# Layer 3's path weights, moved from layer 3's sums into layer 1's sums and kept in memory between them

## What was changed

The product of the radial network's last rows with `M4` moves from layer 3's sums to layer 1's. In a group with an odd number, TensorE makes two products of 128 edges x 256 after the sums of every second tile, from the rows `hs[2]` that the group before has left, and VectorE multiplies each pair by a column of ones and `sh0` (`co`) on the way from PSUM to a buffer `TP`. SyncE stores `TP`, 1 MB for a group, to `paths`, in place of `hidden`. Layer 3's sums load `paths` for each group into `TW`. There the matmuls to `sum_pT`, ScalarE's scaling into `TS` and the load of `M4` are gone, the first two path products are one instruction of VectorE in place of two, and `M4` is loaded in each convolution of layer 1 instead.

```diff
-        s_rbf, s_rt, s_re, s_h, s_he, s_hid, s_keep = (ph.sem(n) for n in ("rbf", "rt", "re", "h", "he", "hid", "keep"))
+        s_rbf, s_rt, s_re, s_h, s_he, s_keep = (ph.sem(n) for n in ("rbf", "rt", "re", "h", "he", "keep"))
+        s_w4, s_wm, s_co, s_tp, s_te = (ph.sem(n) for n in ("w4", "wm", "co", "tp", "te"))
+        s_path = ph.sems_of("path", 2)
         s_g = [ph.pool_dma_sem(f"g{i}") for i in range(R)]
         W1 = ph.sb("W1", [128, B // 2 * 128])
         Wm = [ph.sb(f"Wm{j}", [128, 128]) for j in range(2)]
         rbf = ph.sb("rbf", [128, B * R3])
         rT = ph.sb("rT", [B * R3, 128])
         hs = [ph.sb(f"hs{j}", [2 * C3, B // 2 * 128]) for j in range(3)]
+        W4 = ph.sb("W4", [128, 4 * C3])
+        co = ph.sb("co", [128, NT * 2])
+        TP = ph.ring("TP", 2, [128, B * 4 * C3])
+        h3 = hdr[:].rearrange("p (t c) -> p t c", c=HB)
         G = ph.ring("G", R, [128, D])
         OH = ph.ring("OH", 2, [128, B * P])
-        pS, pR, pH = ph.ps("pS", RP), ph.ps("pR"), ph.ps("pH")
+        pS, pR, pH, pT = ph.ps("pS", RP), ph.ps("pR"), ph.ps("pH"), ph.ps("pT", 2)
...
+                def keep_paths(n):
+                    sp.wait_ge(s_te, 4 * n + 4)
+                    sp.dma_start(paths[radial[order[n]]], TP[n % 2][:]).then_inc(s_path[n % 2], 16)
+
...
+                    for to, of in ((0, 1), (1, 3), (2, 0), (3, 2)):
+                        sp.dma_start(W4[r, to * C3:(to + 1) * C3], dr3["M4"][:, of * C3:(of + 1) * C3]).then_inc(s_w4, 16)
...
-                        sp.wait_ge(s_he, 3 * n + 3)
-                        sp.dma_start(hidden[radial[g]], hs[2][:]).then_inc(s_hid, 16)
+                    if g % 2 == 1:
+                        keep_paths(order.index(g - 1))
+                if NG - 1 in radial:
+                    keep_paths(len(order) - 1)
                 if first:
                     sp.wait_ge(s_keep, 16 * NG)
-                sp.wait_ge(s_hid, 16 * len(order))
+                for j in range(2):
+                    sp.wait_ge(s_path[j], 16 * ((len(order) + 1 - j) // 2))
...
-                            act.wait_ge(s_hid, 16 * n)
+                            act.wait_ge(s_tp, 8 * n)
                         act.activation(hs[j][:], pH[0][:], ACT.Silu).then_inc(s_he, 1)
...
+                co3 = co[:].rearrange("p (t a) -> p t a", a=2)
+                v.memset(co3[:, :, 0:1], 1.0).then_inc(s_co, 1)
+                v.tensor_copy(co3[:, :, 1:2], h3[:, 0:NT, SH:SH + 1]).then_inc(s_co, 1)
+                v.wait_ge(s_w4, 128)
+                v.tensor_scalar(W4[:, C3:2 * C3], W4[:, C3:2 * C3], INV3, None, ALU.mult).then_inc(s_wm, 1)
+                v.wait_ge(s_co, 2)
+
+                def path_pair(n, j):
+                    k = radial[order[n]] * B + 2 * j
+                    v.wait_ge(s_tp, 8 * n + 2 * j + 2)
+                    if n >= 2:
+                        v.wait_ge(s_path[n % 2], 16 * (n // 2))
+                    v.tensor_tensor(TP[n % 2][:, j * 512:(j + 1) * 512].rearrange("p (t a c) -> p t a c", t=2, a=2),
+                                    pT[j % 2][:].rearrange("p (t a c) -> p t a c", t=2, a=2),
+                                    co[:, 2 * k:2 * k + 4].rearrange("p (t a) -> p t a", a=2).unsqueeze(3).to_broadcast(
+                                        [128, 2, 2, 2 * C3]), ALU.mult).then_inc(s_te, 1)
...
                         v.tensor_tensor(a, pS[k % RP][0:P, 0:D], a, ALU.add).then_inc(s_acc, 1)
+                        if g % 2 == 1 and u % 2 == 1:
+                            path_pair(order.index(g - 1), u // 2)
+                if NG - 1 in radial:
+                    for j in range(4):
+                        path_pair(len(order) - 1, j)
...
+                def path_pair(n, j):
+                    if j == 0:
+                        pe.wait_ge(s_he, 3 * n + 3)
+                    if n or j >= 2:
+                        pe.wait_ge(s_te, 4 * n + j - 1)
+                    for t in range(2 * j, 2 * j + 2):
+                        r = slice(t // 4 * C3, t // 4 * C3 + C3)
+                        c = t % 4
+                        pe.matmul(pT[j % 2][:, t % 2 * 256:t % 2 * 256 + 256], hs[2][r, c * 128:(c + 1) * 128], W4[r, :],
+                                  start=True, stop=True).then_inc(s_tp, 1)
+
                 def network(n):
...
+                pe.wait_ge(s_wm, 1)
...
                             next(steps, None)
+                            if g % 2 == 1:
+                                path_pair(order.index(g - 1), u // 2)
+                if NG - 1 in radial:
+                    for j in range(4):
+                        path_pair(len(order) - 1, j)
...
-def gnn3_sum(nc, C, hdr, blk_i, table, hidden, onehots, dr, acc):
+def gnn3_sum(nc, C, hdr, blk_i, table, paths, onehots, acc):
...
-        W4 = ph.sb("W4", [128, 4 * C3])
-        hid = ph.ring("hid", 2, [128, H * 128])
+        TW = ph.ring("TW", 2, [128, B * 4 * C3])
         OH = ph.ring("OH", 2, [128, B * P])
         G = ph.ring("G", 3, [128, B * GW])
         tmp = ph.sb("tmp", [128, B * 3 * C3])
-        TS = ph.ring("TS", 2, [128, B * 2 * C3])
         PQ = ph.ring("PQ", 2, [128, B * PW])
         M = ph.ring("M", 2, [128, B * D])
-        pT = [ph.stack.enter_context(nc.psum_tensor(f"{ph.name}_pT{i}", [128, 1024], F32)) for i in range(2)]
...
-                for h in range(2):
-                    r = slice(h * C3, (h + 1) * C3)
-                    for to, of in ((0, 1), (1, 3), (2, 0), (3, 2)):
-                        sp.dma_start(W4[r, to * C3:(to + 1) * C3], dr["M4"][:, of * C3:(of + 1) * C3]).then_inc(s_w, 16)
                 for g in range(NG):
                     if g >= 2:
-                        sp.wait_ge(s_tp, B * (g - 1))
-                    sp.dma_start(hid[g % 2][:], hidden[g]).then_inc(s_hid[g % 2], 16)
+                        sp.wait_ge(s_m, 2 * g - 2)
+                    sp.dma_start(TW[g % 2][:], paths[g]).then_inc(s_tw[g % 2], 16)
...
-                def scaled(g, half):
-
-                    act.wait_ge(s_tp, B * g + H * half + H)
-                    if g >= 2:
-                        act.wait_ge(s_m, 2 * g - 2)
-                    for t in range(half * H, half * H + H):
-                        k = g * B + t
-                        last = act.activation(rows(TS, g, 2 * C3)[:, t, :],
-                                              pT[half][:, t % H * 256 + 2 * C3:t % H * 256 + 4 * C3], ACT.Copy,
-                                              scale=hdr[:, k * HB + SH:k * HB + SH + 1])
-                    last.then_inc(s_ts, 1)
-
-                def vectors(g, half):
-
-                    act.wait_ge(s_t1, 2 * g + half + 1)
+                for g in range(NG):
+                    act.wait_ge(s_t1, g + 1)
                     if g >= 2:
                         act.wait_ge(s_mm, B * (g - 1))
-                    for t in range(half * H, half * H + H):
+                    for t in range(B):
...
-                def path_weights(g, t):
-                    half = t // H
-                    if t == 0:
-                        pe.wait_ge(s_hid[g % 2], 16 * (g // 2 + 1))
-                    if t % H == 0 and g:
-                        pe.wait_ge(s_t1, 2 * g - 1 + half)
-                        pe.wait_ge(s_ts, 2 * g - 1 + half)
-                    r = slice(half * C3, (half + 1) * C3)
-                    c = t % H
-                    pe.matmul(pT[half][:, c * 256:(c + 1) * 256], hid[g % 2][r, c * 128:(c + 1) * 128], W4[r, :],
-                              start=True, stop=True).then_inc(s_tp, 1)
...
-                        if g + 2 < NG:
-                            for w in behind[t]:
-                                path_weights(g + 2, w)
...
-                def paths(g, half):
-
-                    if half == 0:
-                        v.wait_ge(s_q, g + 1)
-                    v.wait_ge(s_ts, 2 * g + half + 1)
+                def products(g):
+                    v.wait_ge(s_q, g + 1)
+                    v.wait_ge(s_tw[g % 2], 16 * (g // 2 + 1))
                     if g >= 2:
                         v.wait_ge(s_mm, B * (g - 1))
-                    ts = slice(half * H, half * H + H)
-                    v.tensor_tensor(rows(PQ, g, PW)[:, ts, 0:2 * C3].rearrange("p t (a c) -> p t a c", a=2),
-                                    rows(G, g, GW)[:, ts, :].rearrange("p t (a c) -> p t a c", c=C3)[:, :, 0:5:4, :],
-                                    pT[half][:].rearrange("p (t a c) -> p t a c", t=H, c=C3)[:, :, 0:2, :],
+                    v.tensor_tensor(rows(PQ, g, PW)[:, :, 0:2 * C3].rearrange("p t (a c) -> p t a c", a=2),
+                                    rows(G, g, GW).rearrange("p t (a c) -> p t a c", c=C3)[:, :, 0:5:4, :],
+                                    rows(TW, g, 4 * C3)[:, :, 0:2 * C3].rearrange("p t (a c) -> p t a c", a=2),
                                     ALU.mult).then_inc(s_t1, 1)
 
                 def messages(g):
```

(49 more changed lines are left out.)

## What the kernel has to compute

```python
# layer 1, twice (W6, then W7)
h = layer_norm(x, g, bln) @ W.T
x = x + relu(segment_sum(h[row] * norm[:, None], col) + b)

# layer 3
r = silu(silu(silu(edge_rbf @ M1) @ M2) @ M3)          # (E, 64)
tpw = (r @ M4).reshape(-1, 4, C)                       # path weights, C = 64
x0, x1, sh0, sh1 = up0[snd], up1[snd], edge_sh[:, 0], edge_sh[:, 1:]
m0e = tpw[:, 0] * x0 * sh0[:, None] + tpw[:, 3] * einsum('ecx,ex->ec', x1, sh1) * inv3
m1e = tpw[:, 1][:, :, None] * x0[:, :, None] * sh1[:, None, :] + tpw[:, 2][:, :, None] * x1 * sh0[:, None, None]
msg0, msg1 = segment_sum(m0e, rcv), segment_sum(m1e, rcv)
```

## Where the time went without the edit

| | us |
|---|---|
| time, median of 3 runs | 7613.41 |
| lowest and highest run | 7577.42, 7642.78 |
| the profiled execution's own time | 7576.58 |
| its span | 7574.8 |
| layer 1's two convolutions with the stages between them, in the trace | 1914 to 3116 |
| layer 3's sums, in the trace | 6034 to 7014 |

### Profiler output for the unedited kernel

One profiled execution on the slowest core, in us unless ns is written; L12 is line 12 of the kernel. 1 busy time (PEld: TensorE's weight loads), 2 busy tenths in 40 slices (PEclk: granted clock), 3 DMA queues, 4 the chain that ended last, 5 costly groups with the idle time before them and its releaser, 6 DMA issues. The chain is left out here.

```text
span 7574.8 us, 77612 instructions
## 1 busy us (share of the span) xinstructions
PE 4525.4 (60%) x16520; PEld 2986.2 (39%) x16521; DVE 3772.9 (50%) x8912; ACT 2578.7 (34%) x7759; POOL 3268.4 (43%) x3234
## 2 busy tenths in 40 slices
PE   1003665492666577659941003775999688998366
PEld 1001443351333344336621003664777445555234
DVE  7214777106455655531227887666211455555752
ACT  1002554111444344323313553433333344444121
POOL 4777774101677377301135775775000254443000
PEclk8555666696898788769965556887899778777677
DMA  3104222221556344320012002553000133333000
GB/s 106 35 20 48 51 51 33 80 84 40 163 173 168 82 122 122 75 92 30 30 47 24 2 2 57 154 152 95 17 12 4 56 103 105 98 99 91 3 6 20
DMA packets 450159, 521.38 MB, mean 69 GB/s; under 512 B 263115, under 2 KB 337798, under 8 KB 449815
## 3 DMA queue, kind: packets, MB, share of 16 engines
q0 software_dynamic: 146816, 293.58, 15.1%
q1 hardware_dynamic: 303001, 224.17, 10.4%
HBM read 421.19 MB, written 96.14 MB: 68 GB/s over the span
## 5 line engine op out<-in xcount | busy, mean ns | idle before, releaser
L1174 POOL DMA_INDIRECT conv_G<-table,hdr x880 | 832.9, 946 | 490.5 <-issue 219.9
L2760 POOL DMA_INDIRECT sum_G<-table,hdr x440 | 482.2, 1096 | 1243.9 <-POOLq L62 770.0
L1265 PE MATMUL conv_pS<-conv_G,conv_OH 128*125 128x256 f32 x1760 | 637.6, 461 | 359.4 <-issue 195.4
L1232 DVE TENSOR_TENSOR g_acc<-conv_pS,g_acc 125x256 f32 x880 | 373.3, 424 | 509.2 <-PE conv_pS L1265 502.9
L1265 PEld LDWEIGHTS conv_pS<-conv_G,conv_OH 128*125 128x125 f32 x1760 | 310.9, 212 | 679.8 <-issue 334.7
L1201 ACT ACTIVATE conv_G<-conv_G,hdr 128x256 f32<-128x256 f32 x880 | 425.4, 504 | 418.7 <-DMA conv_G<-table,hdr 416.5
L2108 POOL DMA_INDIRECT max_G<-tscore,hdr x440 | 439.8, 999 | 230.5 <-issue 136.7
L823 POOL DMA_INDIRECT att_G<-table,hdr x440 | 467.5, 1063 | 144.3 <-issue 138.1
L2294 POOL DMA_INDIRECT sum_G<-table,hdr x440 | 436.2, 991 | 194.1 <-issue 132.5
L499 POOL DMA_INDIRECT sorted_rows<-front_pay,front_sl x416 | 415.9, 1000 | 209.2 <-issue 126.6
L1017 PE MATMUL att_pS<-att_Wt,att_OH 128*125 128x261 f32 x880 | 379.2, 588 | 159.4 <-DVE att_Wt L898 144.7
(11 more groups left out here) (533 smaller groups left out, 10333.0 us busy)
## 6 DMA issues: line engine op xcount, KB each, us to landing
sum_OH<-onehots SPq DMA_DIRECT2D x110, 500.0 KB, 3.7
onehots<-conv_OH SPq DMA_DIRECT2D x55, 500.0 KB, 3.1
exp_w<-in_L_ffn_w SPq DMA_DIRECT2D x16, 1024.0 KB
f_W<-in_L_ffn_W SPq DMA_DIRECT2D x16, 1024.0 KB
conv_G<-table,hdr POOLq DMA_INDIRECT x880, 2.8
hidden<-conv_hs SPq DMA_DIRECT2D x55, 256.0 KB, 2.7
sum_G<-table,hdr POOLq DMA_INDIRECT x880, 2.9
sum_hid<-hidden SPq DMA_DIRECT2D x55, 256.0 KB, 4.3
```

The source lines that it names most:

```text
L1174: pool.indirect_dma_start(out=G[u][:], out_offset=None, in_=table, in_offset=bass.IndirectOffsetOnAxis(ap=hdr[:, k * HB + SRC:k * HB + SRC ...
L1232: v.tensor_tensor(a, pS[k % RP][0:P, 0:D], a, ALU.add).then_inc(s_acc, 1)
L1265: pe.matmul(pS[k % RP][0:P, 0:D], OH[g % 2][:, u * P:(u + 1) * P], G[u][:], start=True, stop=True).then_inc(s_mm, 1)
L2760: pool.indirect_dma_start(out=G[g % 3][:, t * GW:t * GW + D], out_offset=None, in_=table, in_offset=bass.IndirectOffsetOnAxis(ap=hdr[:, k ...
```

## Forecast, written ahead of the run

The prediction took TensorE to bound layer 3's sums and GpSimd layer 1's; -290 us for layer 3, +80 for layer 1's products and +10 for loads gave -200, so 7410 us from 7613, range 7300 to 7530.

## On the chip

New time over old: 0.9724, so faster.

The kernel takes 7408.52 us (median of 4 runs, 7378.38 to 7418.86) against 7619.56 us before (4 runs, the three above and one more): a ratio of 0.9724, 95% interval 0.9688 to 0.9761, or 211 us less. The profiled execution took 7418.86 us, its span 7417.1 us.

The account below looks back on a forecast made before the run.

Parts of the forecast that it names:

- The total: Whole kernel: 7410 us from 7613, 7300 to 7530 in 8 of 10 cases; faster by over 1% at 0.87.
- -290 us for layer 3: Layer 3's sums: 690 us instead of 980 once the 440 path products leave TensorE, a gain of 290.
- +90 for layer 1: Layer 1's two stages: 80 us for the added products and 10 us for eight more small loads ahead of each stage.
- TensorE is the bound in layer 3's sums; each product holds 0.72 us, and a group shrinks by them.: Layer 3's sums: TensorE bounds a 17.8 us group; without products at 0.72 us each it needs 9.8 at clock 0.79.
- Then GpSimd bounds, 8 x (1.096 + 0.3) = 11.2 us, with VectorE close, and 12.5 us for the three together.: Layer 3's sums after the change: GpSimd's gathers need 11.2 us a group, VectorE 9.6 plus waits; 12.5 taken, 690 us.
- Added to layer 1: TensorE goes from 72% to about 100%; 40 us for each stage.: Layer 1's two stages: products add 5.8 us of TensorE in 20 us; a 550 us stage lengthens by 40 us.
- 10 us for eight more small loads: Ahead of each stage of layer 1: eight more small loads, put at 10 us in the sum.
- That storing 1 MB a group in layer 1 and loading it in layer 3, in place of 256 KB, fits beside the other transfers.: Layer 1's stores and layer 3's loads: 39 GB/s on 121 to 173, at DMA share 0.44 to 0.58, should fit.
- The way to the slower side: TensorE stretches layer 1's stages by a quarter (+275 us), layer 3 gains only 100: about 7790 us; slower by over 1% 0.05.

## Looking back

### Why the prediction came out as it did

The main cause, stated outright: the kernel became faster because in layer 3's sums TensorE no longer waits for a late load, once in nearly every one of 55 groups, and no longer runs at the 1.2 GHz level behind each wait. The time of the 440 matmuls that left the stage was not what it had lost. The kernel before with only that load issued a group earlier took 7321.38 us against 7589.9 (ratio 0.965 [0.962, 0.968]), and its stage went from 980 to 704 us; the change itself brought 980 to 740. The kernel after with all 440 matmuls back but nothing to wait for kept its stage at 742 us; with a load to wait for as well it went to 1121 us. A late load with the matmuls gone was not run, so whether the waits would have cost as much with so little left for TensorE is open.

- **The total.** 7410 us was forecast, with 7300 to 7530, and 7408.52 was measured. That it was met so closely is luck, for two errors cancel: -290 us for layer 3 was -240, and +90 for layer 1 was +22.
- **"TensorE is the bound in layer 3's sums; each product holds 0.72 us, and a group shrinks by them."** This step failed in its mechanism. TensorE was busy 878 of 980 us, but at a granted clock of 0.79, and that clock was treated as given. At the 2.4 GHz level sums and products need 12.8 us a group, less than the 17.8 it took: so much a group took when the load came early and nothing else was changed, with the clock at 0.99 and the stage at 704 us. The rest was the wait for the load (100.8 us in 49 times) and, after each, matmuls of 1.21 us in place of 0.70. The 0.72 us were the difference between two distances of tile starts, 1.69 and 0.97 us; but the kernel puts two products behind one tile of eight and none behind another, and the two take the time of one (0.63 us from their start to that of the next matmul, as for one), so a group holds 7 x 0.72 = 5.0 us of them, not 5.8. The waits (100.8 us) and the time given back (276 us) stand 1 to 2.7: the low level after each wait cost more than the wait. The wait stands right behind the last row of TensorE that the prediction used: that row begins at 6523.61 us, and TensorE stood for the load until 6526.85.
- **"Then GpSimd bounds, 8 x (1.096 + 0.3) = 11.2 us, with VectorE close, and 12.5 us for the three together."** The engine was right: with half of the gathers left out the stage fell from 740 to 607 us. The size was off: the gather's mean did not stay at 1.096 us but rose to 1.365, so a group takes 8 x (1.365 + 0.30) = 13.3 of the measured 13.5 us, and the stage 740 us, not 690. A gather issued while VectorE runs an instruction with both sources in SBUF is held to its end (2.33 us beside one of 1.75 us). Two things made more gathers meet such an instruction. Before the change GpSimd waited 341 us for buffers, and VectorE's instructions fell in part into that; in the kernel before with its load early these waits were gone and the gathers took 1.284 us, with VectorE's work unchanged. And the change moved one source of the path products from PSUM to SBUF; with a source in PSUM there again the gathers took 1.225 us and the stage 680. The Trainium skill says of this, in "SBUF — State Buffer", section "SBUF: two separate sides", that VectorE and GpSimd share a pair of ports under "an exclusive lock, not a bandwidth split", also taken by a VectorE instruction with two SBUF inputs, against a GpSimd operation that reads SBUF; the trace agrees (2.33 us for a gather begun beside one, 0.95 for one alone).
- **"Added to layer 1: TensorE goes from 72% to about 100%; 40 us for each stage."** This failed. The products cost 4 us in both stages together: left out, 1232.7 us became 1228.3. They lie in TensorE's idle time under the gathers, and they raised the granted clock of the two stages, from 0.88 and 0.90 with the products left out to 0.98 and 0.96 with them, which shortened the sums' own matmuls from 611.1 to 553.3 us of busy time. So TensorE went from 69% of the first stage before the change to 81% after it, not to 100%. Here too the clock was taken as fixed. The Trainium skill's "TensorE: Matmul & The Clock Gate", section "Part 1: The HAM clock gate (the "warmup" mystery)", has the default state throttled and "activity releases the throttle"; the two stages agree (0.88 and 0.90 without the products, 0.98 and 0.96 with them).
- **"10 us for eight more small loads" of `M4` ahead of each stage of layer 1.** The size was about right: from first gather to first matmul it was 8.0 us in layer 1's first stage before and 13.6 after, 5.6 more, and SyncE spends 5.0 us more on issuing weights ahead of the second.
- **That storing 1 MB a group in layer 1 and loading it in layer 3, in place of 256 KB, fits beside the other transfers.** It did: a DMA share of 0.56 in layer 3, 0.67 and 0.54 in layer 1, gathers in layer 1 at 0.947 us against 0.946.
- **The way to the slower side**, layer 1 stretched by a quarter, did not come about: its gathers kept their pace.

### What to carry to other kernels

A TensorE that is busy 90% of a stage at a granted clock of 0.79 need not be what the stage loses its time to: ask what the same work takes at the 2.4 GHz level, and look in the waits for the short stop that comes before each slow stretch. Here a third buffer and an earlier place in SyncE's order, with no work moved at all, gave 704 us for the stage where moving 440 matmuls and storing and loading 1 MB a group gave 740. When the stage's bound moves to GpSimd's gathers, count how long VectorE holds them up, and let VectorE read PSUM where it can.

### What the runs showed of the hardware

- Work added to TensorE in stages that another engine bounds made TensorE's other work faster. With the 440 products in layer 1's two stages a matmul of the sums took 418 ns (mean) at a clock of 0.98 and 0.96; with the products left out it took 449 ns at 0.88 and 0.90.
- A short wait can cost more in clock than in time. After a wait of 2.22 us TensorE's matmuls went from 0.70 to 1.21 us for 6.3 us; over the stage 100.8 us of waits went with 276 us of time.
- The granted clock can stay at the 1.2 GHz level while TensorE is busy all the time: in the projection behind layer 1 for 90 us in a row, 87 of them busy, which made 195 to 205 us into 240 to 244 in 3 of 8 profiles. What decides it stays open. The Trainium skill's "TensorE: Matmul & The Clock Gate", section "Seeing it yourself", says that a trace's records of the clock have been unreliable; here the matmuls themselves were longer, 637 ns in place of 391 for the same ones.
- VectorE's instructions with both sources in SBUF held gathers that began beside them, one to 2.33 us; in layer 1, where VectorE's long instructions read PSUM, no gather took over 1.063 us in 880.
